# A state-space stage reordered: two heads' C·B on the row halves, four heads' mixes on the column groups, dt two batches ahead

## The chip, the cores and the metric

One core of one Trainium2 chip. The metric is the device time of one execution of the whole program, in microseconds; an execution is compared with the median of several of the same program. Engines are named as in the profile: PE (TensorE), DVE (VectorE), ACT (ScalarE), POOL (GpSimd), SP (SyncE).

## What the reference computes

Six layers one after another on x of 16 x 256 x 128: a mixture of experts, a state-space layer, the mixture again, then a quantized feed-forward, an attention layer and the feed-forward again. The change touches the state-space layer alone:

```python
h = _rms(hidden, g_in); proj = h @ W_in.T          # z, x, B, C, dt
x = silu(causal_conv(x) + conv_b)                  # 4 taps, 256 channels
dt_h = softplus(mean over a head of (dt_raw @ W_dt.T + b_dt))
logA = dt_h * A; M = tril(exp(lcs_l - lcs_s))      # lcs: running sum of logA
y = (C @ B.T * M) @ x + carried state + x * D      # 8 heads, state 64, head 32
y = _rms(y * silu(z), g_out); return residual + y @ W_out.T
```

The kernel doesn't cut a sequence of 256 into chunks of 64. It treats it as two blocks of 128 rows: per head a lower-triangular 256 x 256 matrix C·B times a decay, of which three 128 x 128 blocks are computed (384 columns, `W_SPAN`), and so the carried state is in the same product.

## The kernel before, in words

`ssm_layer` (L773) runs 16 batches, each a sequence of 256 rows. The program of each engine is written out by hand in its own order, with semaphores between them; there is no planner. `batch_loop` gives every engine one turn per batch: first, a loop over pairs of batches, and three written-out turns at the end. In the turn of batch b, the heads of b are finished while batch b+1 is projected and batch b+2 normalised.

- **Normalise** (`normalised`, L1082 on DVE, L1208 on POOL): mean, variance, inverse root on POOL, and a second root-mean-square, giving `hs`, two batches ahead.
- **Ahead** (one step behind each head of the running batch): PE transposes `hs` (L834); ACT copies the high half `hth` (fp32r), DVE subtracts for the low half `htl` (L1120). A product in three parts, high x high, high x low, low x high (`split3`, L839 to L841), projects dt, x, z, two B and two C pairs into the two banks of `pj`. ACT takes Exp and Ln for softplus (L993, L997), pads x (L995), Silu of z (L1000), high halves of B and C (`bch`, L985); DVE the low halves (`bcl`, L1080), four convolution taps (L1067, L1070), `log_decay`'s four small operations (L1133 to L1137), and `auh`, the high half of decay x triangle (L1113); POOL makes its low half `aul` (L1229). PE turns them into exponents in `d` (L892 to L895; the sum of block 0 comes apart, L880, as a bias `t0`), and ACT's Exp makes `w`, the decays (L1025, L1030).
- **A head** (`cb`, `mix`): PE computes C·B for head h from rows 0 to 63 or 64 to 127 of the `bch` and `bcl` tiles into bank h % 2 of `g` (six matmuls); DVE multiplies by `w` into `gm` (L1188); PE mixes with the tokens `xtok` into 32 of the 128 columns of `y` (fp32, L919, L921; two records each). C·B of head h waits until `gm` of head h-2 is done, and mix of head h-1 follows C·B of head h.
- **Output** of batch b-1: `gate_y` on DVE (L1162, L1165) with D·x and Silu of z; ACT squares (L1038); PE projects out and sums the squares (L930, L932) in bank `misc`; DVE forms the variance (L1169), POOL the root (L1206), DVE adds to x (L1177).

Engine queues are in order, and an instruction's wait holds up all behind it on its engine. `pj` bank 0 is shared by the h transposes, x and every other B or C pair, bank 1 by dt, z and the rest; `misc` by the token transposes (L874) and the output projection. The stage issues no DMA.

Of the kernel before, what the change touches and what calls it, by code (L numbers as in the profile page):

```python
# [19 lines left out]
ALU = mybir.AluOpType  # L20
# [752 lines left out]
def ssm_layer(nc, k):  # L773
    m = k.ssm
    with ExitStack() as ctx:
# [5 lines left out]
        hth, htl = sb("hth", [P, S], FP32R), sb("htl", [P, S], FP32R)  # L781
# [3 lines left out]
        t0 = sb("t0", [P, HEADS])  # L785
# [7 lines left out]
        gm = sb("gm", [P, 2, W_SPAN])  # L793
# [6 lines left out]
        t0_ps = misc[:, 0:HEADS]  # L800
# [7 lines left out]
        q.hth_ready, q.htl_ready, q.pj_ready, q.xpad_ready = sems("hth_ready htl_ready pj_ready xpad_ready")  # L808
# [3 lines left out]
        q.bcl_ready, q.xst_psum, q.xtok_ready, q.t0_psum = sems("bcl_ready xst_psum xtok_ready t0_psum")  # L812
        q.t0_ready, q.d_psum, q.w_ready, q.g_psum, q.gm_ready = sems("t0_ready d_psum w_ready g_psum gm_ready")
# [3 lines left out]
        def batch_loop(engine, batch):  # L817

            batch(0, 0, first=True)
            with engine.Fori(0, B // 2 - 2) as i:  # L820
                batch(2 * i + 1, 1)
                batch(2 * i + 2, 0)
            batch(B - 3, 1)
            batch(B - 2, 0, normalise=False)
            batch(B - 1, 1, normalise=False, last=True)

        with nc.Block() as block:
            @block.tensor
            def _(pe):
                def transpose_h(b):  # L830
                    pe.wait_ge(q.hs_ready, b + 1)
                    pe.wait_ge(q.bcl_ready, 4 + 4 * b - 1)
# [10 lines left out]
                def project(b, j):  # L843

                    if j == X_PAIR:
                        pe.wait_ge(q.htl_ready, b + 1)
                    elif j == Z_PAIR:
                        pe.wait_ge(q.v_ready, b + 1)
                    elif j == B_PAIR:
                        pe.wait_ge(q.xpad_ready, b + 1)  # L850
                    elif j == B_PAIR + 1:
                        pe.wait_ge(q.zs_ready, b + 1)
                    else:
                        pe.wait_ge(q.bcl_ready, 4 + 4 * b + j - C_PAIR + 1)
                    for i in range(2):
                        last = split3(pj[:, j % 2, i, :], m.wh[:, 2 * j + i, :], m.wl[:, 2 * j + i, :], hth[:, :], htl[:, :])
                    last.then_inc(q.pj_ready, 1)

                def project_dt(b):
                    pe.wait_ge(q.htl_ready, b + 1)  # L860
                    pe.wait_ge(q.bcl_ready, 4 + 4 * b)
                    for t in range(BLK):
                        cols = slice(t * P, (t + 1) * P)
                        last = split3(dt_ps[:, t, :], hth[:, cols], htl[:, cols], m.wdth[:, :], m.wdtl[:, :])
                    last.then_inc(q.dt_psum, 1)
# [11 lines left out]
                def sum_block0(b):  # L877
                    pe.wait_ge(q.a_ready, b + 1)
                    pe.wait_ge(q.xtok_ready, b + 1)
                    nc.tensor.matmul(t0_ps, m.later[:, :], ah[:, 0, :], start=True, stop=False)  # L880
                    nc.tensor.matmul(t0_ps, m.later[:, :], al[:, 0, :], start=False, stop=True).then_inc(q.t0_psum, 1)

                def exponents(b, half):
                    pe.wait_ge(q.auh_ready, 2 * b + 2)
                    pe.wait_ge(q.aul_ready, 2 * b + 2)
                    for kind in range(3):
# [6 lines left out]
                        last = nc.tensor.matmul(out, left[:, :], aul[:, blk, hh, :], start=False, stop=kind == 1)  # L893
                        if kind != 1:
                            last = nc.tensor.matmul(out, m.ident_r[:, :], m.masked[:, :].unsqueeze(1).broadcast_to([P, 4, P]),  # L895
# [3 lines left out]
                def cb(b, u, h):  # L899

                    if h == 0:
                        pe.wait_ge(q.bcl_ready, 4 + 4 * b + 4)
                    pe.wait_ge(q.gm_ready, 8 * b + h + 1)
                    rows, part = slice(STATE * (h % 2), STATE * (h % 2) + STATE), h // 2
                    for t, out in ((0, g_ps[:, h % 2, 0:S]), (1, g_ps[:, h % 2, S:W_SPAN])):
                        at, to = slice(t * P, (t + 1) * P), slice(t * P, S)
                        last = split3(out, bch[rows, u, part, at], bcl[rows, u, part, at],
                                      bch[rows, u, 4 + part, to], bcl[rows, u, 4 + part, to])
                    last.then_inc(q.g_psum, 1)

                def mix(b, u, h):

                    pe.wait_ge(q.gm_ready, 2 + 8 * b + h + 1)
                    if h == 0:
                        pe.wait_ge(q.xtok_ready, b + 1)
                        pe.wait_ge(q.yd_own, 2 * b)
                    out = y_ps[HD * (h % 4):HD * (h % 4) + HD, h // 4, :]
                    ch = slice(HD * h, HD * h + HD)
                    nc.tensor.matmul(out, xtok[:, u, 0, ch], gm[:, h % 2, 0:S], start=True, stop=False,  # L919
                                     tile_position=(0, HD * (h % 4)))  # L920
                    nc.tensor.matmul(out[:, P:S], xtok[:, u, 1, ch], gm[:, h % 2, S:W_SPAN], start=False, stop=True,  # L921
                                     tile_position=(0, HD * (h % 4))).then_inc(q.y_psum, 1)
# [13 lines left out]
                def ahead(b, u, at, behind=False):  # L936
                    if at == 0:
                        transpose_h(b)
                    if at == 1:
                        project_dt(b)  # L940
                        project(b, X_PAIR)
                    if at == 2:
                        project(b, Z_PAIR)
                    if at == 3:
                        project(b, B_PAIR)
                    if at == 4:
                        project(b, B_PAIR + 1)
                    if at == 5:
                        project(b, C_PAIR)
                        project(b, C_PAIR + 1)  # L950
                        transpose_xs(b, u, behind)
                    if at == 6:
                        sum_block0(b)
                        exponents(b, 0)
                    if at == 7:
                        exponents(b, 1)

                for at in range(8):
                    ahead(0, 0, at)

                def batch(b, u, first=False, normalise=True, last=False):
                    for h in range(HEADS):
                        cb(b, u, h)
                        if h:
                            mix(b, u, h - 1)
                        if h == 2 and not first:
                            project_out(b - 1)
                        if not last:
                            ahead(b + 1, 1 - u, h, not first)
                    mix(b, u, HEADS - 1)  # L970
                batch_loop(pe, batch)
                project_out(B - 1)

            @block.scalar
            def _(act):
                nc.scalar.sem_inc(q.bcl_ready, 4)
                nc.scalar.sem_inc(q.w_ready, 2)
                nc.scalar.sem_inc(q.gm_ready, 2)
                nc.scalar.sem_inc(q.y_psum, 2)
                act.wait_ge(q.pads, 1)  # L980

                def bc_hi(b, u, j):
                    act.wait_ge(q.pj_ready, 6 * b + j + 1)
                    at = 2 * (j - B_PAIR)
                    nc.scalar.activation(bch[:, u, at:at + 2, :], pj[:, j % 2, :, :], ACT.Copy).then_inc(q.bch_ready, 1)  # L985

                def ahead(b, u, at):
                    if at == 0:
                        act.wait_ge(q.ht_psum, b + 1)
                        nc.scalar.activation(hth[:, :], ht_ps, ACT.Copy).then_inc(q.hth_ready, 1)  # L990
                    if at == 1:
                        act.wait_ge(q.av_ready, b + 1)
                        nc.scalar.activation(ev[:, :, :], av[:, :, :], ACT.Exp, scale=-1.0).then_inc(q.ev_ready, 1)  # L993
                        act.wait_ge(q.pj_ready, 6 * b + X_PAIR + 1)
                        nc.scalar.activation(xpad[:, :, TAPS - 1:], pj[:, 0, :, :], ACT.Copy).then_inc(q.xpad_ready, 1)  # L995
                        act.wait_ge(q.ev_ready, b + 1)
                        nc.scalar.activation(ln[:, :, :], ev[:, :, :], ACT.Ln, bias=1.0).then_inc(q.ln_ready, 1)  # L997
                    if at == 2:
                        act.wait_ge(q.pj_ready, 6 * b + Z_PAIR + 1)
# [1025 lines left out]
```

## Time and profile before

| | us |
|---|---|
| median of 3 runs | 2198.13 (2188.86 to 2198.22) |
| the profiled execution | 2202.91 |
| its span, first to last instruction | 2201.2 |
| PE busy | 1818.6 (83%) |
| DVE busy | 1655.4 (75%) |
| ACT busy | 1057.8 (48%) |
| POOL busy | 919.7 (42%) |
| state-space stage: DVE's first to its last instruction (L1053 to L1177) | 530.6 to 1019.3 |

Busy shares are means over six stages with different limits, so the stage is read by itself: rows with a window or a start time between 530 and 1020. A timeline row gives start and length in us, engine, line, operation, output<-input, shapes, the number of instructions merged in the row, and in brackets the idle time of the engine before it with what ended that. PE ends are modelled; starts are recorded. PEld is a weight load. The clock is the share of TensorE's 2.4 GHz that was granted: 1.00, or 0.50 for 1.2 GHz.

### The profile page before, as it was taken

How to read it: one execution, taken by the hardware profiler on the slowest of the kernel's cores; microseconds unless marked ns; L12 is line 12 of the kernel's file. 1: busy time of each engine (PE TensorE's matmuls, PEld its weight loads, DVE VectorE, ACT ScalarE, POOL GpSimd, SP SyncE). 2: the span in 40 equal slices, each digit the busy share in tenths (PEclk: the TensorE clock that was granted, in tenths of full speed). 3: DMA queues.
4: the chain of work that ended last, by engine and by line, in shares of the span. 5: the costliest groups of instructions: out<-in, count | busy, mean ns of one | idle time of the engine just before them, and what ended most of it. 6: DMA issues, size and time to landing. Idle time of an engine off the chain costs nothing. (4 is left out here: it accounts for less than half of the span.)

```text
span 2201.2 us, 28724 instructions
## 1 busy us (share of the span) xinstructions
PE 1818.6 (83%) x8962; PEld 1364.7 (62%) x8962; DVE 1655.4 (75%) x2602; ACT 1057.8 (48%) x2032; POOL 919.7 (42%) x625
## 2 busy tenths in 40 slices
PE   2999999995999999996999999993666668885665
PEld 2777677674677776764767677772344358884344
DVE  3888888876667777763787888874897589994995
ACT  1866676664445555551766666762332511111332
POOL 2244443434222222221344444432465178893564
PEclk6999999997799999995999999996788789997887
DMA  3100000000000000000000000000000001111001
GB/s 82 53 1 1 1 0 1 0 1 0 1 1 0 0 0 0 0 1 0 1 1 1 0 0 0 0 1 10 1 0 0 7 1 20 19 19 20 1 0 39
DMA packets 37983, 15.50 MB, mean 7 GB/s; under 512 B 20512, under 2 KB 35728, under 8 KB 37904
## 3 DMA queue, kind: packets, MB, share of 16 engines
q1 hardware_dynamic: 35824, 14.54, 2.7%
q8 instruction: 35, 0.57, 0.1%
q14 instruction: 44, 0.36, 0.1%
q10 hardware_dynamic: 2080, 0.02, 0.1%
HBM read 10.36 MB, written 4.19 MB: 7 GB/s over the span
## 5 line engine op out<-in xcount | busy, mean ns | idle before, releaser
L471 DVE TENSOR_TENSOR moe_hl<-moe_h,moe_hh 128x512 fp32r<-128x512 f32 x512 | 414.7, 822 | 162.1 <-ACT moe_h L379 155.4
L378 ACT ACTIVATE moe_hh<-moe_up,moe_bias_t 128x512 fp32r<-128x512 f32 x384 | 266.0, 693 | 258.3 <-PE moe_up L303 245.4
L379 ACT ACTIVATE moe_h<-moe_up,moe_bias_t 128x512 f32<-128x512 f32 x512 | 344.1, 691 | 29.1 <-PE moe_up L303 28.6
L575 POOL TENSOR_TENSOR moe_acc<-moe_acc,moe_prod 128x512 f32<-128x512 f32 x96 | 134.1, 1397 | 272.3 <-DVE moe_prod L479 269.3
L301 PE MATMUL moe_up<-moe_xth,moe_w1h 128*128 128x512 f32 x512 | 225.6, 441 | 0.0
L302 PE MATMUL moe_up<-moe_xtl,moe_w1h 128*128 128x512 f32 x512 | 208.6, 407 | 0.0
L303 PE MATMUL moe_up<-moe_xth,moe_w1l 128*128 128x512 f32 x512 | 207.2, 405 | 0.0
L314 PE MATMUL moe_op<-moe_hl,moe_w2h 128*128 128x512 f32 x512 | 207.0, 404 | 0.0
L313 PE MATMUL moe_op<-moe_hh,moe_w2h 128*128 128x512 f32 x512 | 206.8, 404 | 0.0
L315 PE MATMUL moe_op<-moe_hh,moe_w2l 128*128 128x512 f32 x512 | 206.2, 403 | 0.0
L1776 POOL TENSOR_TENSOR attn_v<-attn_e,attn_qkvw 128x1536 f32<-128x1536 f32 (+1 forms) x32 | 136.9, 4299 | 31.7 <-ACT attn_e L1833 19.0
L301 PEld LDWEIGHTS moe_up<-moe_xth,moe_w1h 128*128 128x128 f32 x512 | 100.2, 196 | 65.3 <-issue 44.6
L1799 PE MATMUL attn_sum<-attn_v,const_ident 128*128 128x128 f32 x1024 | 125.0, 285 | 16.1 <-DVE attn_v L1776 13.9
L1799 PEld LDWEIGHTS attn_sum<-attn_v,const_ident 128*128 128x128 f32 x1024 | 122.3, 201 | 18.2 <-DVE attn_v L1776 15.6
L1188 DVE TENSOR_TENSOR ssm_l_gm<-ssm_l_g,ssm_l_w 128x384 f32<-128x384 f32 x128 | 70.4, 550 | 79.8 <-PE ssm_l_g L841 79.8
L1388 PE MATMUL fp_g_ps<-fp_wg,fp_xqt 128*128 128x352 f32 x128 | 71.6, 652 | 66.0 <-DVE fp_h L1513 54.4
L1833 ACT ACTIVATE attn_e<-attn_score 128x2048 f32<-128x2048 f32 x16 | 30.0, 1877 | 184.8 <-DVE attn_score L1873 184.8
L303 PEld LDWEIGHTS moe_up<-moe_xth,moe_w1l 128*128 128x128 f32 x512 | 100.0, 195 | 23.0
L313 PEld LDWEIGHTS moe_op<-moe_hh,moe_w2h 128*128 128x128 f32 x512 | 98.8, 193 | 24.9 <-DVE moe_prod L479 0.3
L315 PEld LDWEIGHTS moe_op<-moe_hh,moe_w2l 128*128 128x128 f32 x512 | 98.9, 193 | 24.1
L314 PEld LDWEIGHTS moe_op<-moe_hl,moe_w2h 128*128 128x128 f32 x512 | 98.9, 193 | 23.3
L302 PEld LDWEIGHTS moe_up<-moe_xtl,moe_w1h 128*128 128x128 f32 x512 | 101.1, 197 | 16.4
(310 smaller groups left out, 4473.3 us busy)
## 6 DMA issues: line engine op xcount, KB each, us to landing
moe_raw_w<-in_L_ffn_w_dram SPq DMA_DIRECT2D x16, 256.0 KB, 3.2
scratch<-attn_ow SPq DMA_DIRECT2D x64, 32.0 KB, 1.7
attn_back<-scratch SPq DMA_DIRECT2D x8, 256.0 KB, 2.8
out_dram<-const_x SPq DMA_DIRECT2D x1, 2048.0 KB, 8.7
ssm_setup_rows<-in_L_attn_W_in_dram SPq DMA_DIRECT2D x6, 128.0 KB
attn_p_wq<-in_L_attn_w_qkvw_dram SPq DMA_DIRECT2D x1, 256.0 KB, 2.6
fp_setup_w<-in_L_ffn_w_down_dram SPq DMA_DIRECT2D x1, 176.0 KB, 2.4
ssm_setup_wo_rows<-in_L_attn_W_out_dram SPq DMA_DIRECT2D x1, 128.0 KB
```

Source lines behind the costliest of these rows:

```text
L301: nc.tensor.matmul(bank, m.w1h[:, e, cols], xth[:, u, :], start=True, stop=False)
L302: nc.tensor.matmul(bank, m.w1h[:, e, cols], xtl[:, u, :], start=False, stop=False)
L303: nc.tensor.matmul(bank, m.w1l[:, e, cols], xth[:, u, :], start=False, stop=True).then_inc(m.up_done, 1)
L313: nc.tensor.matmul(bank, m.w2h[:, s, :], hh[:, b, :], start=f == 0, stop=False)
L314: nc.tensor.matmul(bank, m.w2h[:, s, :], hl[:, b, :], start=False, stop=False)
L315: nc.tensor.matmul(bank, m.w2l[:, s, :], hh[:, b, :], start=False, stop=f == FC - 1).then_inc(m.down_done, 1)
L378: nc.scalar.activation(hh[:, b, :], up[:, bank, :], ACT.Gelu, bias=m.b1_t[:, s:s + 1])
L379: nc.scalar.activation(h[:, b, :], up[:, bank, :], ACT.Gelu, bias=m.b1_t[:, s:s + 1]).then_inc(m.h_ready, 1)
L471: nc.vector.tensor_tensor(hl[:, b, :], h[:, b, :], hh[:, b, :].bitcast(FP32), ALU.subtract)\
L575: nc.gpsimd.tensor_tensor(acc[:, u, :], acc[:, u, :], prod[:, e % 2, :], ALU.add).then_inc(m.acc_done, 1)
L1776: return ops.tensor_tensor(cube(out[:, :])[:, keys], cube(e[:, part, :])[:, keys], value, ALU.mult)
L1799: last = nc.tensor.matmul(sum_ps[:, part, kind * ROW:(kind + 1) * ROW], k.ident[:, :], src[:, g * ROW:(g + 1) * ROW], start=g == 0, stop=g ...
```

## The change

- **Row pairs** (`cb_pair` for `cb`): C·B of two heads in one run of twelve matmuls, alternating between the row halves, into both banks of `g`. It waits until both products of the pair before are done.
- **Column quads** (`mix_quad` for `mix`): four heads' mixes in one run of eight matmuls, over the four column groups. DVE multiplies in place, into `w`; `gm` goes.
- **Block 0 in PSUM**: the sum that came as a bias of ACT is added by two more matmuls per middle exponent bank; `sum_block0` and `t0` go, and ACT makes one 512-wide Exp of it.
- **Order**: dt and softplus of batch b+2 are done at the end of turn b, so that `hth` and `htl` have two buffers; normalise goes three batches ahead. The second quad of b-1 and its `gate_y` stand near the turn's start. On ACT the last high half comes ahead of Silu of x; on PE the transposes of x and h come ahead of z, and dt last, waiting for Silu of z.
- **Tables**: ACT loads the Exp table by an instruction of its own twice a turn.
- Before the loop there are now the normalising of batches 0 and 1 and a turn -1 without heads.

The core of the diff (PE's parts, and the turns of PE, ACT, DVE and POOL):

```diff
...
+                def cb_pair(b, u, p):
...
+                    pe.wait_ge(q.gm_ready, 2 + 8 * b + 2 * p)
+                    for t, cut in ((0, slice(0, S)), (1, slice(S, W_SPAN))):
                         at, to = slice(t * P, (t + 1) * P), slice(t * P, S)
...
+                        for n, (left, right) in enumerate(((bch, bch), (bch, bcl), (bcl, bch))):
+                            for side in range(2):
+                                rows = slice(STATE * side, STATE * side + STATE)
+                                last = nc.tensor.matmul(g_ps[:, side, cut], left[rows, u, p, at], right[rows, u, 4 + p, to],
+                                                        start=n == 0, stop=n == 2)
...
+                def mix_quad(b, u, c):
...
+                    pe.wait_ge(q.gm_ready, 2 + 8 * b + 4 * c + 4)
...
+                    for t in range(BLK):
+                        for i in range(4):
+                            h, at = 4 * c + i, HD * i
+                            ch = slice(HD * h, HD * h + HD)
+                            cut = slice(0, S) if t == 0 else slice(S, W_SPAN)
+                            last = nc.tensor.matmul(y_ps[at:at + HD, c, t * P:S], xtok[:, u, t, ch], w[:, u, h, cut],
+                                                    start=t == 0, stop=t == BLK - 1, tile_position=(0, at))
...
+                        if kind == 1:
+                            nc.tensor.matmul(out, m.later[:, :], ah[:, 0, hh].unsqueeze(2).broadcast_to(over), start=False, stop=False)
+                            last = nc.tensor.matmul(out, m.later[:, :], al[:, 0, hh].unsqueeze(2).broadcast_to(over),
+                                                    start=False, stop=True)
...
+                def project_dt(b, u):
                     pe.wait_ge(q.htl_ready, b + 1)
...
+                    pe.wait_ge(q.zs_ready, b)
...
+                def batch(b, u, mixes=True, gates=True, ahead=3):
+                    if mixes:
+                        cb_pair(b, u, 0)
+                    if gates:
+                        mix_quad(b - 1, 1 - u, 1)
+                    if ahead >= 1:
+                        project_x(b + 1, 1 - u)
+                        project_bc(b + 1, 1 - u, 0)
+                    if mixes:
+                        cb_pair(b, u, 1)
+                    if gates:
+                        pe.wait_ge(q.xtok_ready, b + 1)
+                        project_out(b - 1)
+                    if ahead >= 1:
+                        project_bc(b + 1, 1 - u, 1)
+                        exponents(b + 1, 0, (0, 1, 2))
+                        exponents(b + 1, 1, (0,))
+                    if mixes:
+                        cb_pair(b, u, 2)
+                        mix_quad(b, u, 0)
+                    if ahead >= 1:
+                        project_bc(b + 1, 1 - u, 2)
+                        exponents(b + 1, 1, (1, 2))
+                        project_bc(b + 1, 1 - u, 3)
+                    if mixes:
+                        cb_pair(b, u, 3)
+                    if ahead >= 1:
+                        transpose_xs(b + 1, 1 - u, gates)
+                    if ahead >= 2:
+                        transpose_h(b + 2)
+                    if ahead >= 1:
+                        project_z(b + 1, 1 - u)
+                    if ahead >= 2:
+                        project_dt(b + 2, u)
...
+                def batch(b, u, mixes=True, gates=True, ahead=3):
+                    if ahead >= 1:
+                        nc.scalar.preload_act_table(ACT.Exp)
+                        x_pad(b + 1)
+                        bc_hi(b + 1, 1 - u, 0)
+                    if gates:
                         square_y(b - 1)
+                    if ahead >= 1:
+                        bc_hi(b + 1, 1 - u, 1)
+                        weights(b + 1, 1 - u, 0, (0, 1, 2))
+                        weights(b + 1, 1 - u, 1, (0,))
+                        bc_hi(b + 1, 1 - u, 2)
+                        weights(b + 1, 1 - u, 1, (1, 2))
+                        bc_hi(b + 1, 1 - u, 3)
+                        x_silu(b + 1, 1 - u)
+                        x_tokens(b + 1, 1 - u)
+                    if ahead >= 2:
+                        ht_hi(b + 2, u)
+                    if ahead >= 1:
+                        z_silu(b + 1, 1 - u)
+                    if ahead >= 2:
+                        nc.scalar.preload_act_table(ACT.Exp)
+                        softplus(b + 2)
...
+                def batch(b, u, mixes=True, gates=True, ahead=3):
+                    if mixes:
+                        masked_pair(b, u, 0)
+                    if gates:
                         gate_y(b - 1, 1 - u)
+                    if ahead >= 1:
+                        log_decay(b + 1)
+                        a_upto(b + 1, 0)
+                        a_upto(b + 1, 1)
+                        bc_lo(b + 1, 1 - u, 0)
+                        convolve(b + 1, (3, 2))
+                    if mixes:
+                        masked_pair(b, u, 1)
+                    if gates:
+                        out_variance(b - 1)
+                    if ahead >= 3:
+                        centre(b + 3)
+                    if ahead >= 1:
+                        convolve(b + 1, (1, 0))
+                        bc_lo(b + 1, 1 - u, 1)
+                    if gates:
+                        out_scaled(b - 1)
+                    if mixes:
+                        masked_pair(b, u, 2)
+                    if ahead >= 3:
+                        variance(b + 3)
+                    if ahead >= 1:
+                        bc_lo(b + 1, 1 - u, 2)
+                        bc_lo(b + 1, 1 - u, 3)
+                    if mixes:
+                        masked_pair(b, u, 3)
+                    if ahead >= 3:
+                        normalised(b + 3)
+                    if ahead >= 2:
+                        ht_lo(b + 2, u)
+                    if ahead >= 3:
+                        mean_square(b + 3)
+                    if ahead >= 2:
+                        dt_bias(b + 2)
+                    if ahead >= 3:
+                        scaled(b + 3)
...
+                def batch(b, u, mixes=True, gates=True, ahead=3):
+                    if ahead >= 1:
+                        a_upto_lo(b + 1)
+                    if gates:
+                        root_out(b - 1)
+                    if ahead >= 3:
+                        squares(b + 3)
+                        root(b + 3)
+                        squares2(b + 3)
+                        root2(b + 3)
...
```

## Rows read from the trace of the kernel before

**Rows 1.** Windows view, steady turns: length, then busy us (instructions) by engine, PE clock, DMA.

```profile
620.00:960.00 340.00, 325.62 (x1970) 237.96 (x1969) 244.54 (x542) 177.44 (x336) 97.04 (x97) 1.00 0.00 0
```

**Rows 2.** Timeline of POOL: root of the output variance, batches 1, 14 and 15.

```profile
635.03 0.69 POOL L1206 TENSOR_TENSOR ssm_l_orstd<-ssm_l_ovar,ssm_neghalf 128x2 f32<-128x2 f32 x1 [3.20 <-DVE ssm_l_ovar L1169]
...
996.87 0.70 POOL L1206 TENSOR_TENSOR ssm_l_orstd<-ssm_l_ovar,ssm_neghalf 128x2 f32<-128x2 f32 x1 [21.46 <-DVE ssm_l_ovar L1169]
1017.94 0.69 POOL L1206 TENSOR_TENSOR ssm_l_orstd<-ssm_l_ovar,ssm_neghalf 128x2 f32<-128x2 f32 x1 [20.38 <-DVE ssm_l_ovar L1169]
```

**Rows 3.** Waits view, 620 to 960: total us, times, longest.

```profile
DVE ssm_l_gm L1188 <- PE ssm_l_g L841: 49.3, 37, 2.5
```

**Rows 4.** Timeline of PE in a steady turn, one head.

```profile
829.94 0.38 PE L839 MATMUL ssm_l_g<-ssm_l_bch 64*128 64x256 f32 x1
...
830.78 0.62 PE L919 MATMUL ssm_l_y<-ssm_l_gm,ssm_l_xtok 128*32 128x256 f32 x2
...
831.55 0.38 PE L839 MATMUL ssm_l_pj<-ssm_l_hth,ssm_wh 128*128 128x256 f32 x1
```

**Rows 5.** Timeline of PE, last batch: heads 0 and 1 side by side.

```profile
987.83 0.38 PE L839 MATMUL ssm_l_g<-ssm_l_bch 64*128 64x256 f32 x1
988.05 0.28 PE L840 MATMUL ssm_l_g<-ssm_l_bcl,ssm_l_bch 64*128 64x256 f32 x1
988.17 0.28 PE L841 MATMUL ssm_l_g<-ssm_l_bch,ssm_l_bcl 64*128 64x256 f32 x1
988.17 0.38 PE L839 MATMUL ssm_l_g<-ssm_l_bch 64*128 64x256 f32 x1
...
988.80 0.27 PE L841 MATMUL ssm_l_g<-ssm_l_bch,ssm_l_bcl 64*128 64x128 f32 x1
```

**Rows 6.** Timeline of PE and its weight loads, last batch: mixes of heads 6 and 7.

```profile
1009.54 1.35 PE L919 MATMUL ssm_l_y<-ssm_l_gm,ssm_l_xtok 128*32 128x256 f32 x3
...
1010.26 0.18 PEld L919 LDWEIGHTS ssm_l_y<-ssm_l_gm,ssm_l_xtok 128*32 128x32 f32 x2
...
1010.39 0.63 PE L921 MATMUL ssm_l_y<-ssm_l_gm,ssm_l_xtok 128*32 128x128 f32 x2
```

**Rows 7.** Timeline of DVE in a steady turn: last of log_decay, gate_y.

```profile
831.98 0.17 DVE L1137 TENSOR_TENSOR ssm_l_al<-ssm_l_a,ssm_l_ah 128x16 fp32r<-128x16 f32 x1
...
849.01 0.87 DVE L1162 SCALAR_TENSOR_TENSOR ssm_l_yd<-ssm_l_xs,ssm_dcol,ssm_l_y 128x256 f32<-128x256 f32 x2 [3.22 <-PE ssm_l_y L921]
849.92 0.69 DVE L1165 TENSOR_TENSOR ssm_l_yg<-ssm_l_yd,ssm_l_zs 128x512 f32<-128x512 f32 x1
```

**Rows 8.** Timelines of POOL and DVE at the stage's start.

```profile
545.75 4.11 POOL L1229 TENSOR_TENSOR ssm_l_aul<-ssm_upto,ssm_l_al 128x1024 fp32r<-128x1024 f32 x2 [3.92 <-DVE ssm_l_al L1137]
...
548.63 2.31 DVE L1113 TENSOR_TENSOR ssm_l_auh<-ssm_upto,ssm_l_ah 128x1024 fp32r<-128x1024 f32 x1
...
552.40 1.24 DVE L1113 TENSOR_TENSOR ssm_l_auh<-ssm_upto,ssm_l_ah 128x1024 fp32r<-128x1024 f32 x1
...
552.52 1.71 POOL L1219 TENSOR_TENSOR const_x<-const_x,ssm_l_xn 128x256 f32<-128x256 f32 x1
```

**Rows 9.** Timelines of PE and ACT: the end of a first exponent bank, and its Exp.

```profile
841.97 0.40 PE L895 MATMUL ssm_l_d<-ssm_masked,ssm_ident_r 128*128 128x512 f32 x1
842.21 0.40 PE L892 MATMUL ssm_l_d<-ssm_l_auh,ssm_ones_r 128*128 128x512 f32 x1
...
842.41 0.60 ACT L1025 ACTIVATE ssm_l_w<-ssm_l_d 128x512 f32<-128x512 f32 x1 [0.82 <-PE ssm_l_d L895]
```

**Rows 10.** Timeline of ACT: a table load and the activation behind it.

```profile
854.20 1.28 ACT L997 ACT_TABLE_LOAD   x1
855.49 0.22 ACT L997 ACTIVATE ssm_l_ln<-ssm_l_ev 128x16 f32<-128x16 f32 x1
```

**Rows 11.** Windows view of two stretches, columns as in rows 1.

```profile
592.40:616.30 23.90, 23.90 (x94) 19.00 (x94) 12.78 (x29) 6.62 (x10) 7.14 (x7) 0.50 0.00 0
...
991.90:1019.30 27.40, 23.42 (x90) 17.25 (x88) 6.22 (x15) 0.63 (x1) 1.39 (x2) 0.50 0.00 1
```

More of the change, by code:

```diff
@@ L875, in transpose_xs, with exponents @@
                     last.then_inc(q.xst_psum, 1)
[L877 to L886, printed above, removed]
+                def exponents(b, half, kinds):
+                    if half == 0 and 0 in kinds:
+                        pe.wait_ge(q.auh_ready, 2 * b + 2)
+                        pe.wait_ge(q.aul_ready, 2 * b + 2)
+                    over = [P, 4, P]
+                    for kind in kinds:
                         j = 3 * half + kind
@@ L958, in _ @@
[L958 to L970, printed above, removed]
+                def batch(b, u, mixes=True, gates=True, ahead=3):
[32 more added lines that the diff above has]
+                        project_dt(b + 2, u)
@@ L1018, in weights, with ht_hi, softplus @@
-                def weights(b, u, half):
-                    for kind in range(3):
+                    act.wait_ge(q.bc_psum, 4 * b + j + 1)
+                    nc.scalar.activation(bch[:, u, 2 * j:2 * j + 2, :], pj[:, 1 - j % 2, :, :], ACT.Copy).then_inc(q.bch_ready, 1)
+                def ht_hi(b, u):
+                    act.wait_ge(q.ht_psum, b + 1)
+                    nc.scalar.activation(hth[:, u, :], ht_ps, ACT.Copy).then_inc(q.hth_ready, 1)
+                def softplus(b):
+                    act.wait_ge(q.av_ready, b + 1)
+                    nc.scalar.activation(ev[:, :, :], av[:, :, :], ACT.Exp, scale=-1.0).then_inc(q.ev_ready, 1)
+                    act.wait_ge(q.ev_ready, b + 1)
+                    nc.scalar.activation(ln[:, :, :], ev[:, :, :], ACT.Ln, bias=1.0).then_inc(q.ln_ready, 1)
@@ new lines, in batch @@
+                    if ahead >= 2:
[6 more added lines that the diff above has]
+                        scaled(b + 3)
+                for b in range(2):
+                    centre(b)
+                    variance(b)
+                    normalised(b)
+                    mean_square(b)
+                    if b:
+                        ht_lo(0, 0)
+                    scaled(b)
@@ L1241, in root_out @@
                     power(orstd, ovar).then_inc(q.orstd_ready, 1)
-                def batch(b, u, first=False, normalise=True, last=False):
-                    for h in range(HEADS):
-                        if not last:
-                            ahead(b + 1, 1 - u, h)
-                        if normalise:
-                            normalised(b + 2, h)
-                        if h == 2 and not first:
-                            root_out(b - 1)
+                def batch(b, u, mixes=True, gates=True, ahead=3):
[8 more added lines that the diff above has]
+                        root2(b + 3)
+                for b in range(2):
+                    squares(b)
+                    root(b)
+                    squares2(b)
+                    root2(b)
                 batch_loop(pool, batch)
```

367 lines of the change are left out of this document (134 added, 233 removed).

## The prediction, made before the change was run

> **What bounds it now.** I read the windows view of the state-space stage first: in 340 us of steady turns TensorE (PE) is busy 325.62, 96%, at a granted clock of 1.00, VectorE (DVE) 244.54, ScalarE (ACT) 177.44, GpSimd (POOL) 97.04 [rows 1]. Next the timeline of POOL, whose root of the output variance comes once per batch: 13 turns from 635.03 to 996.87, 27.83 us each [rows 2]. Per turn that is 26.7 us of PE and 20.0 of DVE. Then the waits: the longest of DVE's is its masked product waiting for PE's C·B product, 49.3 us [rows 3]. So PE sets the pace. The PE timeline shows with what: a head's C·B starts at 829.94, its mix at 830.78 and a projection at 831.55, so 0.84 and 0.77 [rows 4]. Eight heads make 6.7 + 6.2 = 12.9 us of a 27.83 us turn, on 64 of 128 rows (C·B) and 32 of 128 columns (mix) of the array.
>
> **The change, part by part.**
>
> *Row pairs.* Two heads' C·B matmuls now alternate between the two row halves. The kernel before does something near it once, at the last batch, where two heads stand next to each other [rows 5]: the second head's first matmul issues at 988.17, while the first head, begun at 987.83, is at its third, and the second's last issues at 988.80. Two heads are out in about 1.0 + 0.2 us and not in 1.68. Bounds for a pair: 0.84 (all overlaps) to 1.68 (nothing does); I take 0.90, near the lower end, since alternating lets the halves run together from the start.
>
> *Column quads.* Four heads' mixes go side by side in four column groups. Two stand side by side at the stage's end, at clock 0.5 [rows 6]: of the three 256-column records in the first line the third is head 7's. Its weights load at 1010.26, and its line ends at 1010.89, while head 6 goes on at 1010.39 with its 128-column records. Two groups do stream at once. Bounds for a quad: 0.77 (one head) to 3.08 (four in turn); if only two fit, about 1.4. I take 1.1, between two abreast and four.
>
> The Trainium skill ("TensorE: Matmul & The Clock Gate", Part 3, The mechanism) speaks against this: it says a weight load overlaps running matmuls only if the row group differs, and the heads of a quad share all rows. This trace differs: head 7's load starts at 1010.26 under head 6's matmul [rows 6]. By that rule a quad would cost four heads in turn, and the sum would be 2215.
>
> *Exponents.* The block-0 sum moves from a bias into PSUM: each middle kind gets two more 512-column matmuls. Spaced 0.24 [rows 9], 20 per turn instead of 16 add 0.95; two tiny matmuls (0.25) and a DVE copy go. On ACT eight small activations become two of 0.60.
>
> *The order.* What matters is the new chain through a turn. Before, POOL makes `aul` under other work. Now `log_decay`, `auh` on DVE and `aul` on POOL stand directly ahead of the exponents, and these two block each other, in both directions [rows 8]: an `auh` takes 1.24, but 2.31 when it is issued at 548.63 while POOL's two `aul` (4.11) run from 545.75 to 549.86; and POOL's add of 256 elements, issued at 552.52 behind the `auh` of 552.40, takes 1.71 and ends 0.59 after that `auh`. Each waits for the other's whole instruction. So two `auh` and two `aul` run one after another: 2 x 1.2 + 4.1, less 0.3 at the seams, 6.2 us. Bounds: POOL's 4.1 with no blocking, 6.5 with none of the seams.
>
> Turn time from the first C·B pair, running sum in brackets: pair 0.9 and the quad of the batch before 1.1 (2.0); hand-off to DVE 0.3 (2.3; the pair's product is ready earlier); gate_y 0.87 + 0.69, 1.5 with overlap [rows 7] (3.8); log_decay's four small operations, each 0.17 [rows 7] and chained, 0.8 (4.6); `auh` and `aul` 6.2 (10.8). Beside it PE does two projections, a pair, project_out and a projection, done at about 8, and waits 2.8. Then four exponent banks, 13 x 0.24 + 0.3 (14.2); pair 0.9 (15.1); quad 1.1 (16.2); a projection 0.85 (17.05); two exponent banks, 7 x 0.24 (18.8); last projection 0.75 (19.55); its high copy on ACT 0.75 (20.3); the table for Silu 1.3 [rows 10] (21.6); Silu of x 0.65 (22.25), at which the four transposes wait, with the h transposes, z and dt queued behind. Four and two transposes, 0.55 + 0.4 (23.2); z 0.8 (24.0); its Silu 0.75, at which dt waits since they share a bank (24.75), with the next pair behind it; dt 0.75 (25.5). Projections and dt are six matmuls spaced 0.12 (988.05 to 988.17) [rows 5] and 0.1 to 0.2 where the form changes; transposes are taken alike, 0.14 each; ACT's copies are 0.60 [rows 9], and a hand-off from PE's last issue is at most 0.44 (841.97 to 842.41) [rows 9]. DVE has about its 20 us of before and isn't last, except up to `aul`.
>
> So **25.5 us a turn** against 27.83: 2.33 x 13 = 30 us. No DMA moves: this stage issues none, and SP has no part. POOL's root for the output now stands behind `aul`, which ends before its input comes (about 13); dt two batches ahead puts softplus across the turn's end, under the pair and the quad, at no cost; it ends at about 2.3 of the turn (two activations, a load, hand-offs) and is wanted at 3.8; without that cover up to 2.3 would be on the chain.
>
> *Table loads.* A turn now has four (Silu, Exp, Ln, Exp) for three. Three lie in waits; Silu's is in the sum. A switch costs 1.28 and nothing after it: the load at 854.20 is followed by Ln at 855.49 [rows 10]. The Trainium skill ("ScalarE: Activation LUTs", What ACT_TABLE_LOAD costs) adds 1.38 of drain to each switch; no drain shows here. By it the turn would be 26.9 and the sum 2176.
>
> *Tail.* The last batch goes from 987.83 [rows 5] to the end of POOL's root, 1017.94 + 0.69 [rows 2], 30.8 us, most of it at clock 0.50 [rows 11]. After, at that clock a pair is some 1.6 and a quad 2; the chain of pair, quad, gate_y, project_out, pair, quad, product, pair, product, quad, gate_y, project_out, root comes to about 21.3: 9.5 saved. *Head:* a second batch is normalised before the first dt (about 5 later), the first pair comes later by it, the first turns have no gate and no quad; I take nothing, with 8 either way.
>
> **Sum.** 30 + 9.5 = 40 us off the profiled execution's 2202.9, so 2163; the median of the runs stands 4.8 lower, so **2158**.
>
> **Rivals.**
>
> *Shorter chain.* If DVE and POOL share better, `aul` is ready 1.3 earlier: 24.2 a turn, 3.6 x 13 + 9.5 = 56, so 2142. For it: the seams in [rows 8] are short; against it, those rows themselves.
>
> *The clock falls in part of the turns.* PE now waits 2.8 us before the exponents and 1.7 before the x transposes. For it: in two stretches of over 23 us the clock stood at its 1.2 GHz level while PE was busy for all or most of the time, with C·B and mixes, which use part of the array [rows 11]. Against it: 340 us at 1.00 with the same sparse matmuls [rows 1], which now fill the array better. If the exponents run at the low level in half the turns, 3.4 us more each: 27.2 on the mean, 2180.
>
> *The clock stays low: slower.* The same place, but it doesn't come back soon. A turn wholly at 1.2 GHz adds about 11 us, since PE holds 13.25 of the 25.5 on the chain and most of that doubles. It decides from four such turns on (44 against 40 saved); with six it is 2158 + 66 = 2224.
>
> *Quads in turn:* a head's weights wait for the matmuls ahead of them. Then 2.0 more at each of two quads on the chain, 29.5 a turn, 1.67 x 13 = 22 lost and 5 saved in the tail: 2215. Against it: [rows 6].
>
> *A table switch costs twice its load* at x's Silu: 26.8 a turn, 2175; [rows 10] speak against it. *Pairs in turn,* so that the change doesn't do what it says: 0.8 more at each of two pairs on the chain, 27.1, 2179; [rows 5] speak against it.
>
> **How the numbers follow.** About 0.5%, 11 us, is what a measurement of this kernel can tell from no change. Forecast 0.50, shorter chain 0.14, table switch 0.04, pairs in turn 0.04: all faster. The clock in part of the turns 0.16, of which 0.09 is faster and 0.07 the same. The clock staying low 0.07: slower. Quads in turn 0.05, of which 0.03 slower and 0.02 the same, as the quad can overlap by two. Faster 0.81, same 0.09, slower 0.10. The range goes down to 2125 (a turn of 23.5 and 8 us from the head; DVE's 20 us and its waits at a turn's end allow little less) and up to 2192, which takes in the clock in part of the turns; what is left out is below that and the two slower cases.
>
> **What would show it.** In the profile after: C·B matmuls of both halves issuing together, 12 in about 0.9 us; a quad's 16 records in about 1.1; PE's longest wait in a turn ahead of the exponents, put down to POOL's `aul` or DVE's `auh`, of 2 to 3 us, then one on the Silu of x; DVE's or POOL's instruction there stretched to about 2 to 3 us; POOL's root every 25.5 us; the PE clock at 1.00 through the steady turns. I am wrong if the exponents don't wait, if the clock row shows dips, or if turns stay above 27.

## The result, and the profile after

| | before | after |
|---|---|---|
| median of 13 runs each, on one chip | 2190.13 (2180.71 to 2213.98) | 2180.70 (2175.75 to 2183.72) |
| profiled execution | 2202.91 | 2177.97 |
| its span | 2201.2 | 2176.2 |
| state-space stage in it | 530.6 to 1019.3, 488.7 | 529.8 to 990.3, 460.5 |

The ratio is 0.9947 [0.9928, 0.9967]: faster by 9.4 us, where 40 were forecast. The direction is right, the size a quarter of what was forecast.

The windows view of the changed kernel, columns as in [rows 1]: the steady turns, one turn and a half among them, a stretch just before that, and the last batch.

```profile
620.00:960.00 340.00, 276.57 (x2076) 225.65 (x2075) 265.29 (x547) 183.34 (x275) 120.39 (x94) 0.83 0.00 0
762.00:802.80 40.80, 31.66 (x273) 25.88 (x272) 35.63 (x72) 22.61 (x36) 17.32 (x15) 1.00 0.00 0
751.70:762.00 10.30, 9.52 (x65) 8.06 (x63) 6.36 (x17) 7.25 (x11) 2.64 (x3) 0.50 0.00 0
967.00:990.50 23.50, 17.25 (x128) 13.97 (x128) 8.63 (x20) 1.76 (x3) 1.39 (x2) 0.50 0.00 1
```

Against [rows 1], PE is busy 81% of the steady turns and not 96%, and the granted clock is 0.83 and not 1.00. With two levels, 0.50 and 1.00, a mean of 0.83 is 0.17 / 0.5 = 34% of the time at the low one, some 116 us of 340. The second and third row show both levels next to each other.

What that does to a turn stands in the timeline of POOL, the root of the output variance, which answers to [rows 2]; first the row that groups all 16 (shortest, median and longest in ns, then the start of the first and of the last):

```profile
L1245 POOL TENSOR_TENSOR ssm_l_orstd<-ssm_l_ovar,ssm_neghalf x16: 697/697/869, 604.5 to 989.0; 128x2 f32<-128x2 f32 x16
...
741.08 0.70 POOL L1245 TENSOR_TENSOR ssm_l_orstd<-ssm_l_ovar,ssm_neghalf 128x2 f32<-128x2 f32 x1 [2.68 <-DVE ssm_l_ovar L1175]
768.85 0.70 POOL L1245 TENSOR_TENSOR ssm_l_orstd<-ssm_l_ovar,ssm_neghalf 128x2 f32<-128x2 f32 x1 [2.68 <-DVE ssm_l_ovar L1175]
793.05 0.70 POOL L1245 TENSOR_TENSOR ssm_l_orstd<-ssm_l_ovar,ssm_neghalf 128x2 f32<-128x2 f32 x1 [2.68 <-DVE ssm_l_ovar L1175]
```

From 768.85 to 793.05 the clock is 1.00 throughout: **24.20** for that turn. The turn before it, with 10 us at 0.50 in it, took 27.77. The other turns lie between 26.0 and 27.8, and the mean of the twelve from 632.25 to 955.57 is 323.32 / 12 = **26.94**. The change makes a turn that could be 3.6 shorter than before, and the clock takes 2.7 of it back.

Where PE now waits, in the waits view of the changed kernel over 620 to 960 (total us, times, longest):

```profile
PE ssm_l_misc L880 <- ACT ssm_l_xs L1018: 21.6, 12, 1.8
PE ssm_l_d L894 <- POOL ssm_l_aul L1269: 20.6, 11, 2.5
PE ssm_l_pj L838 <- ACT ssm_l_zs L1014: 9.3, 12, 0.8
PE ssm_l_misc L940 <- issue: 8.6, 12, 1.2
```

The first three are the waits that the prediction named; before, DVE waited for PE [rows 3]. One turn of PE, at clock 1.00 up to 802.9:

```profile
780.45 0.38 PE L915 MATMUL ssm_l_g<-ssm_l_bch 64*128 64x256 f32 x2
...
781.28 0.86 PE L930 MATMUL ssm_l_y<-ssm_l_w,ssm_l_xtok 128*32 128x256 f32 x16
782.07 0.39 PE L838 MATMUL ssm_l_pj<-ssm_l_hth,ssm_wh 128*128 128x256 f32 x1
...
785.73 0.68 PE L940 MATMUL ssm_l_misc<-ssm_wo,ssm_l_yg 128*128 128x128 f32 x4 [1.14 <-issue]
...
790.60 0.49 PE L894 MATMUL ssm_l_d<-ssm_l_auh,ssm_later 128*128 128x512 f32 x1 [2.15 <-POOL ssm_l_aul L1269]
...
794.03 0.38 PE L915 MATMUL ssm_l_g<-ssm_l_bch 64*128 64x256 f32 x2
...
801.54 0.66 PE L880 MATMUL ssm_l_misc<-const_ident,ssm_l_xs 128*128 128x128 f32 x4 [1.80 <-ACT ssm_l_xs L1018]
...
803.98 0.34 PE L838 MATMUL ssm_l_pj<-ssm_wdth,ssm_l_hth 128*128 128x8 f32 x1 [0.78 <-ACT ssm_l_zs L1014]
```

A pair takes 781.28 - 780.45 = 0.83, a quad 782.07 - 781.28 = 0.79, the exponents 794.03 - 790.60 = 3.43; the waits are 2.15, 1.80 and 0.78. The wait of 1.14 ahead of the output projection was not foreseen. The profile names no releaser for it, but in the code that projection waits for ACT's square of the gated y (`yq`), which ends at 785.00 + 0.63 = 785.63, and the projection starts 0.10 later. Behind the 1.80, at 802.9, the clock falls. In a turn before, the same exponents stand behind a wait of 2.33 and at the low level; timeline of PE:

```profile
738.64 0.79 PE L894 MATMUL ssm_l_d<-ssm_l_auh,ssm_later 128*128 128x512 f32 x1 [2.33 <-POOL ssm_l_aul L1269]
```

Its 0.79 stands against 0.49 above. The work that the exponents wait for, timeline of DVE and of POOL in the clean turn, and of ACT, at `yq` and at the turn's end:

```profile
784.47 0.17 DVE L1147 TENSOR_TENSOR ssm_l_al<-ssm_l_a,ssm_l_ah 128x16 fp32r<-128x16 f32 x1
784.56 4.05 DVE L1152 TENSOR_TENSOR ssm_l_auh<-ssm_upto,ssm_l_ah 128x1024 fp32r<-128x1024 f32 x2
...
784.80 5.56 POOL L1269 TENSOR_TENSOR ssm_l_aul<-ssm_upto,ssm_l_al 128x1024 fp32r<-128x1024 f32 x2 [4.11 <-DVE ssm_l_al L1147]
...
789.14 1.70 DVE L1083 TENSOR_SCALAR ssm_l_cv<-ssm_l_xpad,ssm_cw,ssm_cb 128x256 f32<-128x256 f32 x2
...
785.00 0.63 ACT L1036 ACTIVATE ssm_l_yq<-ssm_l_yg 128x512 f32<-128x512 f32 x1
...
799.56 1.28 ACT L1018 ACT_TABLE_LOAD   x1
800.86 0.63 ACT L1018 ACTIVATE ssm_l_xs<-ssm_l_cv 128x512 f32<-128x512 f32 x1
```

Two `auh` that took 1.24 each alone [rows 8] take 4.05 together here, and two `aul` 5.56 where they took 4.11: they block each other as forecast. From the end of `log_decay` (784.47 + 0.17 = 784.64) to the exponents at 790.60 it is 6.0. The table load is 1.28, and the activation follows 0.02 later, as in [rows 10].

### The profile page after: what moved, and what is told of

Its sections match the earlier page's. It is cut to its first block and busy times, and to the rows that moved or that the text cites. A ratio compares the mean times of both kernels' runs of the same rounds, so it can differ in the third digit from the quotient of the medians.

```text
span 2176.2 us, 28482 instructions
## 1 busy us (share of the span) xinstructions
PE 1728.0 (79%) x8994; PEld 1327.3 (61%) x8994; DVE 1665.9 (77%) x2586; ACT 1061.9 (49%) x1951; POOL 946.8 (44%) x625
## 5 line engine op out<-in xcount | busy, mean ns | idle before, releaser
L1269 POOL TENSOR_TENSOR ssm_l_aul<-ssm_upto,ssm_l_al 128x1024 fp32r<-128x1024 f32 x32 | 89.3, 2809 | 96.5 <-DVE ssm_l_al L1147 96.5
```

## The experiments

Theory: PE, no longer the bound, now waits inside each turn, and for that the clock falls in nearly every turn. Rivals: the shorter chain isn't there, DVE has become the bound, or the column groups don't run side by side. The added matmuls below write into a bank that the next matmul overwrites, so they don't change what the kernel computes. The four in e, the four in f and the four in g each shared a chip and its runs of the kernel before: medians 2200.53, 2192.90 and 2189.44. One kernel that ran in two of these groups had ratios 0.005 apart, so comparisons across groups are good to about that.

**The two kernels once more.**

> The kernel before once more, unaltered, for a second profile. Theory A (the clock and an unlucky profile explain the miss): its profiled execution lies near 2190 and not 2203, and its state-space stage is about 10 us shorter than the 488.7 of the first profile, because the low-clock stretch at its start is shorter. Theory B (the chain alone): the stage is again 486 to 491, and the 13 us between executions lie elsewhere.

> The changed kernel once more, unaltered, beside the kernels below. Theory A (the clock falls in about every turn, in each execution alike): 2174 to 2186, 0.5 to 1.0% under the kernel before, falls of the clock in most turns of the profile. Theory B (the first profile of it was an unlucky one): fewer falls, 2150 to 2165.

Measured: the kernel before 2190.34 in one execution, below the other seven of its chip (2193.59 to 2208.40), with a state-space stage of 474.3 and not 488.7, 14 shorter where 10 were expected; the changed kernel 2183.74 (2175.27 to 2186.08), ratio 0.9948 [0.9924, 0.9971]. Theory A holds in both. Windows view of the kernel before in this execution, the two stretches of [rows 11], the second shifted with the last batch, and its grouped row of POOL's root:

```profile
592.40:616.30 23.90, 22.91 (x143) 17.06 (x142) 18.57 (x42) 11.94 (x21) 8.04 (x8) 1.00 0.00 1
991.00:1007.00 16.00, 11.99 (x73) 9.04 (x73) 5.80 (x14) 0.63 (x1) 1.39 (x2) 0.88 0.00 1
...
L1206 POOL TENSOR_TENSOR ssm_l_orstd<-ssm_l_ovar,ssm_neghalf x16: 695/697/699, 599.4 to 1005.6; 128x2 f32<-128x2 f32 x16
```

Both stretches that stood at 0.50 in [rows 11] are at 1.00 and 0.88 here; another stood at 0.66, from 730 to 750. Fifteen turns took 1005.6 - 599.4 = 406.2, and 417.1 in the execution that the prediction was made from (600.8 to 1017.9). In the kernel before, too, the clock falls now and then, in a place that differs from one execution to the next; its slow last batch belongs to that one execution. Nor does it fall only where PE waits: ahead of the fall at 592.4 in [rows 11], the windows view of the kernel before has PE busy for 6.97 of 7.40 us, with no wait over 0.22. What set off that fall is not shown.

```profile
585.00:592.40 7.40, 6.97 (x39) 4.57 (x38) 4.08 (x11) 3.24 (x8) 0.17 (x1) 1.00 0.00 0
```

**The waits filled with matmuls that nobody reads.** Nine 512-column matmuls ahead of the exponents and seven ahead of the x transposes (e2), the nine alone (e3), the seven alone (g3), four in place of nine (g4). In e2 and g3 the wait for `xs_ready` stands behind the seven; in e3 and g4 it stays where it was:

```diff
+ def warm(bank, n):
+     for _ in range(n):
+         nc.tensor.matmul(bank, m.ident_r[:, :], m.masked[:, :].unsqueeze(1).broadcast_to([P, 4, P]), start=True, stop=True)
  def transpose_xs(b, u, behind):
-     pe.wait_ge(q.xs_ready, b + 1)
      if behind:
          pe.wait_ge(q.o_ready, b - 1)
+         warm(misc[:, :], 7)                  # e2, g3
+     pe.wait_ge(q.xs_ready, b + 1)
...
      if half == 0 and 0 in kinds:
+         pe.wait_ge(q.w_ready, 6 * b + 1)
+         warm(d_ps[:, 0, :], 9)               # e2, e3; 4 in g4
          pe.wait_ge(q.auh_ready, 2 * b + 2)
```

> The changed kernel, with nine 512-column matmuls that nothing reads in PE's wait before the exponents and seven in its wait before the x transposes. Theory A (turns of 27 instead of 24.2 are the clock falling because PE waits): the clock row of the steady turns goes to 1.00, a turn takes 24.2 to 24.8, the time falls by about 30, to 2147 to 2155. Theory B (the clock is low only where PE waits anyway, and the turn is set by DVE, POOL and ACT): the clock rises, but a turn stays at 26.9 and the time at 2178 to 2185.

> The same, but only the nine matmuls before the exponents. Theory A: about half of the falls go, turns of 25.5 on the mean, 2160 to 2170. Theory B: 2178 to 2185.

> The changed kernel with the 7 unread matmuls ahead of the x transposes alone, the wait of about 2.2 ahead of the exponents left as it is. Theory A (the wait ahead of the exponents, which comes right behind the thin work of project_out, is what lets the clock fall): falls remain in most turns, turns of 25 to 27, 2165 to 2180. Theory B (only the sum of PE's idle time in a turn counts, so either filler serves): 2136 to 2148, granted clock 0.95 or more over 640 to 900.

> The changed kernel with 4 unread matmuls ahead of the exponents in place of 9, so that some 1.2 us of the wait are left. Theory A (the clock answers to how much of that stretch PE works): falls in part of the turns, 2143 to 2165, between 2138 with nine and 2181 with none. Theory B (any work there will do, or the order of the waits matters and not the matmuls): as with nine, 2135 to 2142. Theory C (it takes the whole wait filled): 2170 to 2183.

| | median us | ratio to before | clean turn | clock, 640 to 900 |
|---|---|---|---|---|
| after (f1) | 2183.74 | 0.9948 [0.9924, 0.9971] | 24.2 (after) | 0.82 |
| e2, both | 2134.37 | 0.9706 [0.9668, 0.9744] | 24.04 | 0.99 |
| e3, nine | 2138.11 | 0.9716 [0.9680, 0.9752] | 24.03 | 0.96 |
| g4, four | 2139.82 | 0.9766 [0.9738, 0.9794] | 24.03 | 0.97 |
| g3, x alone | 2157.10 | 0.9858 [0.9828, 0.9888] | 24.2 | 0.94 |

The windows rows behind the last column, of f1, e3 and e2, then of g4 and g3, and two roots of POOL in e2, a clean turn of 725.81 - 701.77 = 24.04 apart:

```profile
640.00:900.00 260.00, 208.98 (x1567) 171.23 (x1568) 199.49 (x417) 141.29 (x211) 92.78 (x77) 0.82 0.00 0
```

```profile
640.00:900.00 260.00, 224.75 (x1828) 183.48 (x1826) 222.73 (x464) 153.63 (x231) 104.10 (x83) 0.96 0.00 0
706.00:860.00 154.00, 129.14 (x1109) 105.84 (x1101) 132.88 (x284) 95.02 (x143) 61.25 (x52) 1.00 0.00 0
```

```profile
640.00:900.00 260.00, 240.67 (x1942) 194.52 (x1943) 225.66 (x474) 156.10 (x235) 104.79 (x84) 0.99 0.00 0
```

```profile
640.00:900.00 260.00, 212.63 (x1813) 173.33 (x1814) 225.85 (x474) 156.20 (x235) 104.82 (x84) 0.97 0.00 0
```

```profile
640.00:900.00 260.00, 221.14 (x1790) 178.96 (x1789) 215.74 (x455) 154.64 (x232) 99.54 (x83) 0.94 0.00 0
```

```profile
701.77 0.70 POOL L1252 TENSOR_TENSOR ssm_l_orstd<-ssm_l_ovar,ssm_neghalf 128x2 f32<-128x2 f32 x1 [2.68 <-DVE ssm_l_ovar L1182]
725.81 0.70 POOL L1252 TENSOR_TENSOR ssm_l_orstd<-ssm_l_ovar,ssm_neghalf 128x2 f32<-128x2 f32 x1 [2.68 <-DVE ssm_l_ovar L1182]
```

And in the timeline of PE of e3, the nine in their place (the line of the added matmuls is L875):

```profile
795.19 2.23 PE L875 MATMUL ssm_l_d<-ssm_masked,ssm_ident_r 128*128 128x512 f32 x9
```

Work that computes nothing makes the kernel over 40 us faster. The clean turn hardly changes, 24.20 to 24.03, so what is saved are the falls: the clock is the cause, and in the changed kernel what lets it fall in nearly every turn is PE's waiting. In 154 us of e3, six turns, it doesn't fall once. Both e2 and e3 lie below the ranges of their theories A; theory B is refuted in both. The two waits don't count alike. Against the changed kernel's 2180.7, the nine ahead of the exponents give 43, more than the half expected, the seven ahead of the x transposes 24, both 46; by the ratios it is 2.3%, 0.9% and 2.4%. Four do most of what nine do: 1.7 us apart by the medians, 0.005 by the ratios, which is what two groups can differ by; g4 lies in the range of its theory B. Of g3's two expectations neither holds, its time lies between them: falls remain in 9 of its 13 turns, of 25.5 to 26.7, the other four take 24.2.

**`aul` made on DVE,** so that DVE and POOL don't hold each other up:

```diff
  a_upto(b + 1, 0)
+ a_upto_lo(b + 1, 0)     # DVE: aul[:, t] = upto x al
  a_upto(b + 1, 1)
+ a_upto_lo(b + 1, 1)
...
- a_upto_lo(b + 1)        # the same two products on POOL
```

> The changed kernel, with both halves of the decay triangles made on DVE, so that DVE and POOL no longer block each other there; no extra matmuls. From log_decay to the exponents 4.7 instead of 6.0. Theory A: PE waits 1.0 less, the clock falls less often at that place: turns of 24.5 to 26, 2150 to 2168. Theory B (the chain sets the turn whatever the clock): 1.3 less in each of 13 turns, 2160 to 2166. Theory C (DVE is the bound by now): DVE has 2.3 more to do, turns of 28, 2190 to 2200.

> The changed kernel with aul on VectorE, as in the run e4, beside the next kernel on one chip. Theory A (the clock still falls in part of the turns here, at a granted clock of 0.92 over 640 to 900, and that costs time): 6 to 9 us above the next kernel. Theory B (the falls left over lie where they cost nothing, since VectorE's chain hides them): within 3 us of the next kernel. Ratio to the kernel before 0.967 to 0.972 by both.

Measured: 2132.68 (2130.64 to 2135.42), ratio 0.9693 [0.9656, 0.9730]; on the other chip 2133.43, 0.9741 [0.9717, 0.9765]. Timelines of DVE and PE in e4, and its windows row:

```profile
810.47 1.22 DVE L1152 TENSOR_TENSOR ssm_l_auh<-ssm_upto,ssm_l_ah 128x1024 fp32r<-128x1024 f32 x1
811.60 1.22 DVE L1159 TENSOR_TENSOR ssm_l_aul<-ssm_upto,ssm_l_al 128x1024 fp32r<-128x1024 f32 x1
812.74 1.22 DVE L1152 TENSOR_TENSOR ssm_l_auh<-ssm_upto,ssm_l_ah 128x1024 fp32r<-128x1024 f32 x1
813.87 1.22 DVE L1159 TENSOR_TENSOR ssm_l_aul<-ssm_upto,ssm_l_al 128x1024 fp32r<-128x1024 f32 x1
...
815.33 0.49 PE L894 MATMUL ssm_l_d<-ssm_l_auh,ssm_later 128*128 128x512 f32 x1 [0.97 <-DVE ssm_l_aul L1159]
...
640.00:900.00 260.00, 215.82 (x1780) 178.61 (x1773) 221.21 (x495) 158.82 (x239) 42.78 (x61) 0.92 0.00 0
```

All four products take 815.09 - 810.47 = 4.6 on one engine, against 790.36 - 784.56 = 5.8 on two above; from the end of `log_decay` to the exponents it is 4.8 against 6.0. PE waits 0.97 and not 2.15, clean turns take 23.0, and the clock stands at 0.92. That DVE is the bound is refuted: it took on two more products of 1.22 in a turn, and the turn got shorter. The time lies below the ranges of theories A and B, since both gains that they held apart come together: twelve turns from 627.90 to 914.36 take 23.9 each, the clean turn is 1.2 shorter than in the changed kernel, and the falls that are left add 0.9 a turn and not 2.7.

**Both together,** `aul` on DVE, four unread matmuls ahead of the exponents and six ahead of the x transposes:

> The triangles on DVE as in e4_aul_dve, with four unread matmuls before the exponents and six before the x transposes. Theory A: the clock stays at 1.00, every turn takes the 23.0 that an undisturbed turn of e4_aul_dve takes, 10 to 14 us less than it: 2118 to 2123. Theory B (the falls left in that kernel cost nothing on the chain): 2130 to 2135.

> aul on VectorE with 4 unread matmuls ahead of the exponents and 6 ahead of the x transposes, as in the run f2. Theory A: turns of 22.8, granted clock 0.98 over 640 to 900, 6 to 9 us under g1. Theory B: the same turns but within 3 us of g1.

Measured: 2126.72 (2122.64 to 2132.51), 0.9693 [0.9650, 0.9736]; again 2126.09 (2125.50 to 2128.57), 0.9709 [0.9686, 0.9733]. On one chip that is 7.3 below g1, as theory A had it: the falls that were left did cost. The ratio of g1 lies just above the 0.967 to 0.972 that was expected. Clean turns take 22.8, those with a fall 24.3, and the clock is 0.98 in f2. The first time was some 4 us above what was expected. This is the fastest version, by the medians 54 us under the changed kernel.

**Pairs and quads with their heads in turn,** on top of e3: the loop over the two row halves outside the six matmuls (f3), the loop over four heads outside that over blocks (f4).

```diff
- for t, cut in ...:
-     for n, (left, right) in ...:
-         for side in range(2):
+ for side in range(2):                        # f3
+     for t, cut in ...:
+         for n, (left, right) in ...:
...
- for t in range(BLK):
-     for i in range(4):
+ for i in range(4):                           # f4
+     for t in range(BLK):
```

> The kernel e3_warm_exp, whose clock is nearly steady, with the six matmuls of one row half before the six of the other. Theory A (the halves overlap in this order too, as at the last batch of the kernel before, a pair of 1.2 instead of 0.87): 0.3 more at each of two pairs on the chain, 8 in all, 2144 to 2148. Theory B (only alternating matmuls overlap, a pair of 1.68): 21 more, 2157 to 2161. Theory C (PE's pairs aren't on the chain): 2138.

> The kernel e3_warm_exp with a quad's heads one after another, both blocks of one column group before the next group. Theory A (column groups stream at once in any order): a quad stays at 0.8 to 1.2, 2138 to 2148. Theory B (a head's weight load waits for the matmuls ahead of it, a quad of about 3.1): 2.3 more at each of two quads on the chain, 2190 to 2198.

Measured: 2155.51 (2151.71 to 2156.52), 0.9817 [0.9779, 0.9855], and 2140.48 (2136.17 to 2158.07), 0.9774 [0.9718, 0.9830]. Timeline of PE, a pair of f3 and a quad of f4:

```profile
742.50 0.38 PE L921 MATMUL ssm_l_g<-ssm_l_bch 64*128 64x256 f32 x1
...
742.85 0.38 PE L921 MATMUL ssm_l_g<-ssm_l_bch 64*128 64x256 f32 x2
...
743.68 0.86 PE L936 MATMUL ssm_l_y<-ssm_l_w,ssm_l_xtok 128*32 128x256 f32 x16
```

```profile
749.43 0.88 PE L936 MATMUL ssm_l_y<-ssm_l_w,ssm_l_xtok 128*32 128x256 f32 x16
750.23 0.39 PE L838 MATMUL ssm_l_pj<-ssm_l_hth,ssm_wh 128*128 128x256 f32 x1
```

In turn, the second head of a pair still starts 0.35 behind the first, and the pair takes 743.68 - 742.50 = 1.18, so alternating is worth 0.35 a pair. The clean turn gets 0.7 longer (24.7 and 24.06); the 15 turns from the first root to the last take 359.1 in f3 and 349.0 in f4, falls of the clock in both among them, and f3's first root comes 4.7 later, of which 2.8 lie ahead of the stage (it starts at 533.0 and 530.2) and the rest was not followed: together the 15 us between the two. The mechanism is that of theory A, the total nearer the other's. A quad with its heads in turn takes 750.23 - 749.43 = 0.80, the same as alternating: the order of issue makes no difference, the four column groups run side by side.

## Why the prediction was wrong, step by step

**What held.** PE bound the stage before: once its work shrank, the clean turn shrank until something else ended last. Pair 0.83 (0.90 forecast), exponents 3.43 (3.4), the blocking of `auh` and `aul` 6.0 (6.2), PE's waits 2.15, 1.80 and 0.78 (2.8, 1.7, 0.75), table switch 1.28 with no drain. By the sentence in the Trainium skill ("TensorE: Matmul & The Clock Gate", Part 3, The mechanism) that a weight load overlaps running matmuls only if the row group differs, a quad would by estimate cost four heads in turn; f4's 0.80, close to the 0.77 of one head [rows 4], speaks against that for column groups. The 1.38 of drain that the Trainium skill gives ("ScalarE: Activation LUTs", What ACT_TABLE_LOAD costs) does not show either: 0.02 lies between load and activation. So the rivals of quads in turn and of a table switch that costs twice its load fall, and pairs in turn too: even issued so, in f3, a pair took 1.18 and not 1.68.

**The step that failed: the turn's sum, 25.5 us, was made at a clock of 1.00.** It had PE wait 2.8 + 1.7 + 0.75 us in a turn, and priced those waits at their length alone. The 340 us at 1.00 of [rows 1] were held against a fall; but there PE was busy 96%, and the sum itself had taken it to about 80%. The evidence was from a PE that hardly waited, and the change was about to end that. "The PE clock at 1.00 through the steady turns" was the sign asked for, and it is 0.83. The rival *the clock falls in part of the turns* had the right mechanism and a mean of 27.2 a turn; 26.94 was measured. At 0.16 it was priced far too low. Its own working was off twice, in opposite directions: the chain beneath it is 24.2 and not 25.5, and the falls, in nearly every turn and not in half, cost 2.7 a turn and not 1.7. That its 2180 meets the measured 2180.7 is luck. That the clock would stay low is refuted: the longest stretch seen among steady turns of the profile after is the 10 us above.

**The chain was 1.3 too long.** The clean turn of 24.20 is the number of the rival *shorter chain*, though not by its reason: the blocking is as long as forecast, 6.0. The exponents start 790.60 - 780.45 = 10.15 behind the first pair (10.8 forecast), the second quad is done at 795.65 - 780.45 = 15.2 (16.2; it costs 0.78 and not 1.1), and the x transposes start at 21.1 (22.25).

**The tail and the head.** 9.5 us were to come from the last batch, most of it from its clock of 0.50 in [rows 11]. At that clock it nearly does: from the last root but one to the last it takes 1017.94 - 996.87 = 21.1 in the execution of [rows 2] and 988.99 - 976.03 = 13.0 after the change, 8.1 less, with the clock at 0.50 in both. But in e1 that fall is mostly absent, 0.88 from 991 to 1007, and the same stretch takes 1005.62 - 991.59 = 14.0: against it one us is saved, and the batch after the change runs at 0.50. The profiled execution of before stood 12.8 above the median of its 13 runs, and not the 4.8 that the prediction took from three. The head, put at nothing with 8 either way, costs: the first root comes 604.5 - 529.8 = 74.7 after the stage's start, against 66.8 in e1 (599.4 - 532.6) and 70.2 in the execution that the prediction was made from (600.8 - 530.6). In the other profiles of kernels that start like the changed one it is 69 to 75, which was not followed further.

**The sum again, from e1 to the profile after.** Thirteen turns from the second root to the last but one: 991.59 - 627.17 = 364.4 before, 976.03 - 632.25 = 343.8 after, 20.6 saved (30 forecast). Only 10.3 of that is the steady turn, twelve times 27.80 against 26.94; 5.1 are a fall of the clock in e1 itself (the 0.66 from 730 to 750), and 5.2 come from the thirteenth turn, where the work for batches ahead runs out (25.6 and 20.5). The last batch gives 1.1 (9.5), the head loses 7.9 (0); the turn between the first two roots is alike (27.8). That is 13.8, the difference of the two stages (474.3 and 460.5); the two executions differ by 2190.34 - 2177.97 = 12.4. In e2, where the clock held, the 15 turns took 344.7 and not 384.5.

What stays open: why the wait ahead of the exponents counts for more than the one ahead of the x transposes, and what lets the clock fall in the kernel before, where PE hardly waits.

## What to carry to other kernels

Before a matmul stage is made shorter, ask what PE will do in the time it gains. If the answer is that it waits once or more in each turn, the granted clock of the profile before is no evidence for after: price the turn at both levels and let a falling clock be the forecast, not a rival; then see whether useful work, or a few matmuls that nobody reads, fits into the waits. And see whether a slow stretch in the one profiled execution is there in a second one before its end is counted as a saving.

## What was not expected of the hardware

- Four fp32 matmuls on four column groups stream together whether their heads alternate or come in turn: 0.79 and 0.80 for a quad, against 0.77 for a single head before.
- Four unread matmuls in a turn, some 1 us of PE's work, are worth 2180.7 - 2139.8 = 41 us in all (1.8% by the ratios).
- POOL's `aul` held not only DVE's `auh`: two DVE operations with one tensor input, the first convolution tap at 789.14, took 1.70 beside it, and 0.73 in e4 at 815.61 with POOL idle:

```profile
815.61 0.73 DVE L1083 TENSOR_SCALAR ssm_l_cv<-ssm_l_xpad,ssm_cw,ssm_cb 128x256 f32<-128x256 f32 x2
```
